# A feature-major layout for the on-chip features of a DLRM tower, with gram matrices that read them with a stride

## The edit

`xt` holds, for each slot, 27 rows of 128 samples in place of 128 rows of 27 features. ScalarE's copies into it, which wrote every 27th element, or runs of four features, now write rows of 128 samples; VectorE's split of the dense feature, which read every 27th element, reads one row. The grams, which read 27 neighbouring elements for a sample, now read 27 elements that lie 128 elements (512 bytes) apart, for both operands. The same bytes of slot 2 serve as a staging buffer at the start.

```diff
-        xt = sb("xt", [P, SLOTS, P, F])
+        xt = sb("xt", [P, SLOTS, F, P])
...
-                    act.copy(xt[:, s:s + 2, :, R + k:R + k + 1].rearrange("d a p f -> d a (p f)"),
+                    act.copy(xt[:, s:s + 2, R + k, :],
                              select_ps[:, bank, 0:COLS].rearrange("d (a p) -> d a p", a=2)
                              ).then_inc(selected_copied, 1)
                 else:
-                    act.copy(xt[:, s, :, R + k], select_ps[:, bank, 0:P])
-                    act.copy(xt[:, 0, :, R + k], select_ps[:, bank, P:COLS]).then_inc(selected_copied, 1)
+                    act.copy(xt[:, s, R + k, :], select_ps[:, bank, 0:P])
+                    act.copy(xt[:, 0, R + k, :], select_ps[:, bank, P:COLS]).then_inc(selected_copied, 1)
...
-                act.copy(xt[:, h % SLOTS, :, g * GROUP:g * GROUP + n].rearrange("d p f -> d f p"),
+                act.copy(xt[:, h % SLOTS, g * GROUP:g * GROUP + n, :],
                          turn_ps[:, t % 2, 0:n * P].rearrange("d (f p) -> d f p", p=P)).then_inc(turned_copied, 1)
...
-                x = xt[:, h % SLOTS, :, 0:1].rearrange("d (j q) f -> d j (q f)", j=NJ)
+                x = xt[:, h % SLOTS, 0, :].rearrange("d (j q) -> d j q", j=NJ)
...
-                                       xt[:, s, p, :], xt[:, s, p, :], start=True, stop=True,
+                                       xt[:, s, :, p], xt[:, s, :, p], start=True, stop=True,
                                        tile_position=(0, j * QUAD))
```

More of the change, by code:

```diff
@@ L194, in stage @@
                 return gram_sb[0:VP, 0:n]
-            return xt[0:VP, SLOTS - 1, :, :].rearrange("d p f -> d (p f)")[:, s * SLOT:s * SLOT + n]
+            return xt[0:VP, SLOTS - 1, :, :].rearrange("d f p -> d (f p)")[:, s * SLOT:s * SLOT + n]
         def weight_stage(s, n):
```

## What the kernel has to compute

```python
e = jnp.stack([tbl_0[ids[:, 0]], ..., tbl_25[ids[:, 25]]], axis=1)      # (2048, 26, 128)
combined = jnp.concatenate([dense[:, None, :], e], axis=1)              # (2048, 27, 128)
interactions = jnp.einsum('bfd,bgd->bfg', combined, combined)
z = jnp.concatenate([dense, interactions[:, iu, ju]], axis=1)           # upper triangle, 351 pairs
h = jnp.concatenate([z, dense], axis=1)                                 # 607 columns
h = jnp.maximum(h @ W_top1 + b_top1, 0.0)                               # 512
h = jnp.maximum(h @ W_top2 + b_top2, 0.0)                               # 256
y = h @ W_top3                                                          # 1
```

## The kernel as it stood

| | |
|---|---|
| median of 3 runs | 397.67 us (397.42 to 406.31) |
| the profiled execution: time, span | 401.69 us, 399.9 us |
| mean granted TensorE clock | 0.966 |
| TensorE matmul busy | 333.5 us (83% of the span) |
| TensorE weight load busy | 311.2 us (78%) |
| VectorE busy | 267.8 us (67%) |
| ScalarE busy | 177.8 us (44%) |
| GpSimd busy | 254.9 us (64%) |

### Profiler output for the unedited kernel

How to read it: one execution, slowest core, us unless ns; L and a number is a source line. 1 busy time by engine, 2 the same in 40 slices (tenths; PEclk the granted TensorE clock), 3 DMA queues, 4 the chain that set the end, 5 groups by cost and what they waited for, 6 DMA issues and landing times.

```text
span 399.9 us, 14663 instructions
## 1 busy us (share of the span) xinstructions
PE 333.5 (83%) x6352; PEld 311.2 (78%) x6352; DVE 267.8 (67%) x783; ACT 177.8 (44%) x295; POOL 254.9 (64%) x264
## 2 busy tenths in 40 slices
PE   0867678978899889988899789988899889988666
PEld 0756568867889789987899688987899788987665
DVE  4999589945759576884759666874679565951311
ACT  2354472642625463362625462453535372545304
POOL 6777777777777777777766777577757777300000
PEclk9999999995999999998999999999999899999959
DMA  8998436435253523462253423462243424301020
GB/s 220 261 247 200 134 88 212 117 80 146 54 174 98 149 63 95 151 167 76 54 184 81 150 55 95 141 149 85 79 147 76 142 54 144 109 16 55 16 64 0
DMA packets 34057, 46.26 MB, mean 116 GB/s; under 512 B 20360, under 2 KB 23560, under 8 KB 33993
## 3 DMA queue, kind: packets, MB, share of 16 engines
q1 hardware_dynamic: 25034, 28.44, 24.3%
q0 software_dynamic: 8192, 16.79, 16.0%
q10 hardware_dynamic: 767, 0.09, 0.1%
HBM read 38.21 MB, written 7.09 MB: 113 GB/s over the span
## 4 chain that ended last, share of the span: by engine, by line
PE 70%; ACT 9%; DVE 9%; issue 4%; DMA 4%; SPq 3%; DVEq 0%
PE select_ps L630 33%; PE gram_ps L658 12%; PE mlp_ps L672 8%; PE mlp_ps L684 6%; DVE onehot L518 5%; ACT xt L392 5%; PE turn_ps L645 5%; PE mlp_ps L674 3%; DMA xt<-in_tbl 2%; SPq L256 2%; DVE tab_lo L493 2%; ACT xt L381 1%; DMA late<-z_dram 1%; ACT late L399 1%; PE select_ps L746 1%
## 5 line engine op out<-in xcount | busy, mean ns | idle before, releaser
L353 POOL DMA_INDIRECT rows_sb<-in_tbl,idx x256 | 254.0, 992 | 89.0 <-issue 74.4
L518 DVE TENSOR_SCALAR onehot<-ids_sb,row_ids_f 125x256 fp32r<-125x256 int32 x640 | 195.8, 379 | 28.3 <-PE select_ps L630 27.8
L630 PE MATMUL select_ps<-onehot,tab_hi 125*128 125x256 f32 x640 | 163.7, 294 | 21.3 <-DVE onehot L518 20.2
L630 PE MATMUL select_ps<-onehot,tab_lo 125*128 125x256 f32 x640 | 158.2, 285 | 0.1
L630 PEld LDWEIGHTS select_ps<-onehot,tab_hi 125*128 125x128 f32 x640 | 123.2, 193 | 26.5 <-issue 22.3
L630 PEld LDWEIGHTS select_ps<-onehot,tab_lo 125*128 125x128 f32 x640 | 123.6, 193 | 0.3 <-issue 0.3
L392 ACT COPY xt<-turn_ps 128x512 f32<-128x512 f32 (+1 forms) x80 | 82.5, 1094 | 21.9 <-PE turn_ps L645 21.9
L658 PE MATMUL gram_ps<-xt 128*27 128x27 f32 x4096 | 54.8, 196 | 24.6 <-ACT xt L392 11.7
L658 PEld LDWEIGHTS gram_ps<-xt 128*27 128x27 f32 x4096 | 45.5, 107 | 36.0 <-issue 18.4
L381 ACT COPY xt<-select_ps 128x256 f32<-128x256 f32 x50 | 34.1, 681 | 65.2 <-PE select_ps L630 64.0
L645 PE MATMUL turn_ps<-ident,rows_sb 128*128 128x128 f32 x272 | 42.3, 281 | 10.0 <-ACT xt L392 10.0
(11 more groups left out here) (82 smaller groups left out, 284.3 us busy)
## 6 DMA issues: line engine op xcount, KB each, us to landing
ids_sb<-in_ids_cols SPq DMA_DIRECT2D x24, 384.0 KB
z_dram<-gram_sb SPq DMA_DIRECT2D x7, 864.0 KB
rows_sb<-in_tbl,idx POOLq DMA_INDIRECT x256
xt<-in_tbl SPq DMA_DIRECT2D x8, 448.0 KB
late<-z_dram SPq DMA_DIRECT2D x84, 26.0 KB
rows_sb<-in_dense SPq DMA_DIRECT2D x16, 64.0 KB
ids_sb<-in_ids_cols SPq DMA_DIRECT2D x8, 128.0 KB
late<-in_w SPq DMA_DIRECT2D x4, 256.0 KB
```

Source lines behind the costliest of these rows:

```text
L353: gp.indirect_dma_start(out=rows_sb[:, h % 2, f, :], out_offset=None, in_=gathered_tables[f - 1], in_offset=bass.IndirectOffsetOnAxis(ap=i ...
L518: ins = dve.tensor_scalar(onehot[:, (c0 + c) % RING, :], ids_sb[0:VP, n % 2, k % IDS_PART, :], row_ids_f[:, int(k == NS - 1), r:r + 1], No ...
L630: mm = pe.matmul(select_ps[:, s % 2, 0:COLS], tab[:, VAT[k] + r, :], onehot[:, (c0 + c) % RING, :], start=(r == 0 and tab is tab_hi), stop ...
```

## A guess before measuring

The prediction took TensorE to bound the kernel where the change acts, with 70% of the chain. It summed 398 - 10 (copies) + 57 to 103 (strided grams) = 445 to 491 us and took 460, range 384 to 525.

## On the chip

Slower: a run takes 8.8% more time than it did.

The changed kernel takes 434.49 us (median of 4 runs, 432.23 to 436.26) against 399.9 us before (median of 4, 397.42 to 406.31): a ratio of 1.0884 (95% interval 1.0771 to 1.0998), slower. The ratio leaves out the run of 406.31 us, a slow one, over 1.5% above the fastest of its kernel.

The account below looks back on a forecast made before the run.

Parts of the forecast that it names:

- a strided read in itself costs 0.5 to 0.9 ns an element: Grams on TensorE's chain: each of 4,096 instructions streaming 27 elements gains 14 to 25 ns, 57 to 103 us in all.
- the lower bound: Low end of the price borrowed for the grams' strided TensorE reads: 0.5 ns an element.
- The assumption that weight loads still hide behind the matmuls: Grams on TensorE: strided weight loads stay hidden, adding nothing to the 57 to 103 us; otherwise the loss is more.
- The gain of the copies, 10 us: ScalarE's copies out of PSUM: 0.4 us less per 128x512 copy, some 1.2 us per turn, about 10 us over eight turns.
- The other side, 388 us if the stride were free: Grams' reads ignore the stride, 14 ns stay, only the copies' gain is left: 388 us; chance 0.20 of over 2% faster.

## Afterwards

### Why the prediction came out near, by a mechanism that was not the one it named

- **The outcome.** The forecast was 460 us, in a range of 384 to 525, slower; measured were 434.49 us, a ratio of 1.0884 (1.0771 to 1.0998). Slower was right, and so was its seat: the grams on TensorE's chain. A batch of 64 samples took 1.77 us before and 3.24 to 3.30 after, and TensorE was busy with all 32 batches for 106.9 us in place of 54.8, 52 us more.

- **The main cause.** The stationary and the moving operand of a gram are the same 27 elements, 512 bytes apart; read at that step from the same place within the 512 bytes, the two operands get in each other's way. With one index altered, so that the two operands came from samples 64 bytes apart, the kernel took 402.17 us with batches of 2.18 us; with 256 bytes between them it took 434.29 us with batches of 3.3 (one run each, on a chip where the kernel before took 403.9). With rows of 129 elements, a step of 516 bytes, it took 401.76 us with batches of about 2.15. What is shown is a collision by address; how the memory is divided was not measured. In the kernel with 256 bytes, too, an operand of one gram met that of another on the same place, since a batch works on four samples 128 bytes apart and its reads overlap (a weight load lasts 214 ns, and one starts every 26).

- **The step that failed: a strided read in itself costs 0.5 to 0.9 ns an element.** The price was borrowed from VectorE and ScalarE. With the moving operand alone strided a batch took about 2.2 us, with the stationary alone about 2.2: (2.2 - 1.77) us over a batch's 128 instructions of 27 elements is 0.12 ns an element. The Trainium skill (Advanced Engine Details and Errata, SBUF Cachelines) says that accesses that each touch a new 16-byte line pay a penalty; the trace agrees in kind, with 0.45 us a batch for one operand. Only the two reads on one place reach 0.44 ns an element (1.5 us over the same count), close to the lower bound by chance.

- **The assumption that weight loads still hide behind the matmuls.** It was named as a risk, and it did not hold: with the weight loads' read alone strided, a load took 170 ns in place of 105 (medians) and a batch about 2.2 us in place of 1.77. In the change the weight loads' reads are one of the two sides of the collision. The Trainium skill (SBUF — State Buffer, Who interferes with whom) gives TensorE two independent read ports, one for each operand, and says that TensorE and ScalarE never wait on anyone. The traces differ: two strided reads on one place took 3.3 us a batch against 2.2 for either, and ScalarE's copy of 0.37 us lasted 3.13 us inside a batch. The measurement decides.

- **The gain of the copies, 10 us.** The copies were undersized: the median of ScalarE's copies of transposed rows fell from 1,226 ns to 586, by 0.64 us and not 0.4. TensorE's waits for copies fell from 21.7 us to 11.7, as forecast. But the new layout with neighbouring gram reads took 400.93 us against 405.93, a ratio of 0.9879 (0.9784 to 0.9973): about 5 us. There the waits at the grams that the profile puts down to issue grew from 10.2 us to 16.7, which would account for most of the rest; what these waits are stays open.

- **Why 31 us more and not 52.** The profiled span grew by 30.6 us (399.9 to 430.5), though TensorE was busy with the grams 52 us longer. Its waits in front of the grams fell by 18.7 us (24.6 to 5.9): the 10.2 us that the profile calls issue are gone, the longer batches leave none, and ScalarE's copies are waited for 5.8 us less. In front of the transposes it waited 4.2 us less for copies (10.0 to 5.8). New waits for VectorE came on top: for one-hots 24.1 us in place of 20.2, for the last split 5.8 in place of 1.0. These terms make 38 us. Of the 7 us to 30.6, TensorE's other matmuls account for some 4 (all its work grew by 48.0 us, the grams by 52.1); the granted clock was higher (0.992 against 0.966), and the shares were not set apart. Nor was the cost of blocking VectorE (322.2 us busy against 267.8) tried by itself; it goes together with the collision in every run.

- **The other side, 388 us if the stride were free.** Without the collision the change with rows of 129 took 401.76 us, where the kernel before took 405.93 on that chip: at best a small gain, of one run, at a granted clock of 0.991 against 0.954 to 0.979. The new layout with neighbouring reads took 400.93 there, so even a free stride did not give 388. And the stride was not free: batches took 2.15 us in place of 1.77.

### What to carry to other kernels

When both operands of a matmul walk down a column of the same tile, try a row pitch that does not bring every element to one place: here 129 elements in place of 128 took 401.76 us against 405.93 for the kernel before (one run), where rows of 128 had made it 8.8% slower. The price of a strided TensorE read can't be borrowed from VectorE's or ScalarE's; stride one operand at a time, then both, and see whether the costs add. Look at the longest duration of instructions that did not change, not at the median: here the one-hots, with 342 ns median and 3,283 longest, pointed at the reads of another engine.

### What the runs showed of the hardware that was not expected

- Two TensorE reads at a step of 512 bytes collide when they start from the same sample (3.3 us a batch), and not when all operands in flight are kept 64 bytes apart (2.18) or at a step of 516 bytes (2.15). With 256 bytes between the operands of a gram they collide too (3.3), but there the operands of neighbouring grams still meet.
- While they collide, ScalarE's copies into `xt` and VectorE's one-hots are held up for up to the whole batch, though the one-hots go to another tile: the longest took 3,283 ns for a median of 342. One strided read alone did not do it (longest 587).
- GpSimd's row fetches were stretched (3.03 us in place of 0.95) beside instructions of VectorE that were held up; in a batch without any, three took 0.94 to 0.95 us.
- ScalarE's copy from PSUM to SBUF of 128x256 takes 373 ns into rows and 682 into every 27th element.
